# Five PSUM banks divided otherwise between the maxima and the scores of an attention kernel

## The edit

Two constants change. They set the number of tensors `mx_bank` and `st_bank` and the distance of the waits in MX (`mx_read >= no - MX_BANKS + 1`) and ST (`exp_done >= no + f.tiles - ST_BANKS`, where `f.tiles` is 2 for self and cross, 1 for text and camera). The order of the steps on every engine does not depend on them and stays.

```diff
 P_RING = 2
-ST_BANKS = 3
-MX_BANKS = 2
+ST_BANKS = 2
+MX_BANKS = 3
 MISC_BANKS = 2
```

## What the kernel has to compute

```python
def _attn(x, ctx, wq, wk, wv, wo, bo, heads):
    ...
    sim = jnp.einsum('bhid,bhjd->bhij', q, k) * scale
    a = jax.nn.softmax(sim, axis=-1)
    out = jnp.einsum('bhij,bhjd->bhid', a, v)
    out = out.transpose(0, 2, 1, 3).reshape(b, n, heads * dh)
    return out @ wo + bo
...
h1 = _ln(x, n1_g, n1_b)
x = _attn(h1, h1, q1, k1, v1, o1_w, o1_b, heads) + x
h2 = _ln(x, n2_g, n2_b)
x = _attn(h2, context, q2, k2, v2, o2_w, o2_b, heads) + x
h3 = _ln(x, n3_g, n3_b)
proj = h3 @ ff_w1 + ff_b1
a, g = jnp.split(proj, 2, axis=-1)
ff = a * jax.nn.gelu(g, approximate=False) @ ff_w2 + ff_b2
return ff + x
```

## Where the time went without the edit

| | |
|---|---|
| time, median of 3 runs | 857.45 us (857.33 to 863.43) |
| the profiled execution, its own time | 854.92 us |
| its span in the profile | 853.1 us |
| granted TensorE clock, mean | 0.977 |
| TensorE busy | 771.5 us (90%) |
| VectorE busy | 588.9 us (69%), of it the maxima 412.2 us, 683 ns each |
| ScalarE busy | 528.6 us (62%), of it the exponentials 357.2 us |
| chain that ended last | PE 66%, DVE 19%, ACT 8%, issue 5% |

### Profiler output for the unedited kernel

One profiled execution on the slowest core, in us unless ns is written; L12 is line 12 of the kernel. 1 busy time (PEld: TensorE's weight loads), 2 busy tenths in 40 slices (PEclk: granted clock), 3 DMA queues, 4 the chain that ended last, 5 costly groups with the idle time before them and its releaser, 6 DMA issues.

```text
span 853.1 us, 24589 instructions
## 1 busy us (share of the span) xinstructions
PE 771.5 (90%) x10074; PEld 404.1 (47%) x10074; DVE 588.9 (69%) x1227; ACT 528.6 (62%) x1069; POOL 265.7 (31%) x295
## 2 busy tenths in 40 slices
PE   8779999889898888989999999989899998999996
PEld 6434444444343334444444444445445565555554
DVE  7676776658777776676767676767438657777772
ACT  4236666646555666767676666767766655656654
POOL 6653565652344211131221122131414312111111
PEclk9969999989899999999999999999999999999999
DMA  6552434333334121111111111110333333444410
GB/s 140 147 151 75 131 106 114 80 116 85 99 95 122 38 66 37 36 42 37 37 45 48 49 47 51 37 26 19 86 87 100 92 99 110 130 119 126 134 33 16
DMA packets 65771, 68.40 MB, mean 80 GB/s; under 512 B 16088, under 2 KB 59740, under 8 KB 63932
## 3 DMA queue, kind: packets, MB, share of 16 engines
q1 hardware_dynamic: 64988, 66.04, 28.0%
q10 hardware_dynamic: 672, 0.80, 0.3%
HBM read 46.61 MB, written 19.78 MB: 78 GB/s over the span
## 4 chain that ended last, share of the span: by engine, by line
PE 66%; DVE 19%; ACT 8%; issue 5%; POOL 1%; DMA 0%; ACTq 0%; DVEq 0%; POOLq 0%
PE misc L886 26%; PE o_bank L1138 14%; PE mx_bank L1082 11%; DVE neg_max L1376 10%; PE st_bank L1113 9%; ACT probs L1297 3%; DVE rest L1352 2%; PE misc L897 1%; ACT hT L1192 1%; PE misc L1149 1%; PE misc L1060 1%; PE misc L1061 1%; DVE x_sb L1358 1%; PE misc L1094 1%; DVE ctx_sb L1438 1%
## 5 line engine op out<-in xcount | busy, mean ns | idle before, releaser
L1376 DVE TENSOR_REDUCE neg_max<-mx_bank 128x1 f32<-128x512 f32 (+3 forms) x640 | 412.2, 683 | 166.1 <-PE mx_bank L1082 165.1
L1297 ACT ACTIVATE probs<-st_bank 128x512 f32<-128x512 f32 (+1 forms) x672 | 357.2, 570 | 176.0 <-PE st_bank L1113 174.1
L1082 PE MATMUL mx_bank<-k_rows,q_rows 48*128 48x256 bf16 (+2 forms) x768 | 180.5, 346 | 29.6 <-DVE neg_max L1376 25.5
L1138 PE MATMUL o_bank<-probs,v_rows 128*32 128x256 f32 (+2 forms) x2688 | 177.4, 380 | 1.1 <-ACT probs L1297 1.0
L1113 PE MATMUL st_bank<-q_rows,k_rows 64*128 64x256 bf16 (+1 forms) x1216 | 150.2, 278 | 12.1 <-ACT probs L1297 10.8
L1082 PEld LDWEIGHTS mx_bank<-k_rows,q_rows 48*128 48x128 bf16 (+1 forms) x768 | 49.8, 95 | 122.2 <-DVE neg_max L1376 90.4
L1113 PEld LDWEIGHTS st_bank<-q_rows,k_rows 64*128 64x128 bf16 (+1 forms) x1216 | 58.6, 98 | 101.1 <-issue 49.5
L1138 PEld LDWEIGHTS o_bank<-probs,v_rows 128*32 128x32 f32 (+1 forms) x2688 | 74.9, 111 | 61.3 <-issue 29.0
L886 PE MATMUL misc<-hT,w_ff 128*32 128x256 f32 x1280 | 77.4, 381 | 3.2 <-ACT hT L1192 3.2
L1510 POOL TENSOR_TENSOR ff_buf<-ff_buf 128x1280 f32<-128x1280 f32 x8 | 23.2, 2898 | 120.7 <-DVE ff_buf L1367 120.7
L886 PEld LDWEIGHTS misc<-hT,w_ff 128*32 128x32 f32 x1280 | 39.6, 110 | 31.0 <-ACT hT L1192 5.2
(11 more groups left out here) (132 smaller groups left out, 960.1 us busy)
## 6 DMA issues: line engine op xcount, KB each, us to landing
ctx_scr<-ff_buf SPq DMA_DIRECT2D x16, 384.0 KB, 3.6
k_rows<-ctx_scr SPq DMA_DIRECT2D x16, 240.0 KB
k_rows<-ctx_scr SPq DMA_DIRECT2D x24, 160.0 KB
kc_rows<-xT_scr SPq DMA_DIRECT2D x48, 80.0 KB
k_rows<-ctx_scr SPq DMA_DIRECT2D x8, 480.0 KB
qk_parts<-cakv_scr SPq DMA_DIRECT2D x8, 480.0 KB, 4.1
qk_scr<-qk_parts SPq DMA_DIRECT2D x16, 192.0 KB, 3.0
k_rows<-ctx_scr SPq DMA_DIRECT2D x8, 320.0 KB
```

What stands on the lines that cost most here:

```text
L1082: last = nc.tensor.matmul(mx_bank[no % MX_BANKS][0:n_q, r * f.nk:(r + 1) * f.nk], q_of(f, b)[row:row + f.rows, slot, q0:q0 + n_q], k_of(f, ...
L1138: last = nc.tensor.matmul(o_bank[HW * k:HW * (k + 1), half_of * f.nq:(half_of + 1) * f.nq], v_tile(f, b, kt, ks, GH * g + k), probs[0:ks, ...
L1297: nc.scalar.activation(probs[:, u % P_RING, k, 0:2 * f.nq], bank[:, 0:2 * f.nq], ACT.Exp, scale=f.scale).then_inc(exp_done, 1)
L1376: nc.vector.tensor_reduce(neg_max[c % 2][0:f.n_q, col:col + f.per_bank], mx_bank[no % MX_BANKS][0:f.n_q, 0:f.per_bank * f.nk].rearrange("p ...
```

## Expected

The prediction took TensorE, busy 90% of the span with its queue in program order, to bound the kernel where the change acts. 857 - 13 + 37 + 6 = 887 us, less VectorE's catch-up slack, gave 883 us, range 860 to 905 us.

## Measured

Change in run time: +1.8%.

The change made the kernel slower: 876.41 us median of five runs (868.41 to 877.08) against 857.45 us (855.19 to 863.43), a ratio of 1.018 over all runs with a 95% interval of 1.014 to 1.0221. (The two medians alone give 1.022, the upper end of it: slower is certain, slower by more than 2% is not.)

The account below looks back on a forecast made before the run.

Parts of the forecast that it names:

- The cost: Score pairs in self and cross attention wait for both exponentials of the pair before: +37 us longer waits, +6 us new ones.
- The gain: Third maxima bank: fills wait for the third reduction before, not the second; half of TensorE's 25.5 us waits goes, -13 us.
- New waits: Score pairs that follow each other within 1.1 to 1.65 us and did not wait begin to, +6 us.
- The slack that VectorE uses to catch up: Some of the delay is slack in which VectorE's reductions catch up, taking the sum of 887 to 883 us.
- The round trip to ScalarE: From a pair's matmuls to its first exponential 0.43 us; shortest distance between two pairs grows from 1.10 to about 1.65 us.
- Text and camera attention: These write one score bank at a time and lose little; no separate size given.
- The other side: Score pairs mostly far enough apart, second exponential hidden, all 25.5 us removed: about 842 us; faster by over 1% had chance 0.07.

## Review

### Why the prediction was right, and which term was mis-sized

The prediction was slower, 883 us within 860 to 905 us; the kernel went from 857.45 to 876.41 us. Direction, range and mechanism of the cost held. The cost term was too large, its parts were off in both directions, and the gain's size was right in part by luck.

- **Main cause.** Self and cross attention write scores two heads at a time. With three score banks (PSUM banks that ScalarE's exponentials read) such a pair waits for the first exponential of the pair before, with two for both, and TensorE's program order holds everything behind it. With only the score bank taken (two maxima banks) the kernel took 889.46 us, 3.6% more than before, and with only the longer wait in the pairs, all banks as before, 884.63 us. TensorE's matmuls waited 10.8 us on exponentials before, 73.7 us in the changed kernel. The third maxima bank (read by VectorE's reductions) gave less back than that.
- **The gain, forecast as half of the 25.5 us that TensorE's matmuls wait on VectorE's reductions, -13 us.** The size held: the kernels with and without the third maxima bank, both with two score banks, differ by 13.1 us (889.46 - 876.41; 11 to 15 us if each is taken against its own runs of before). How it comes about did not hold in full. Almost the whole direct wait went (25.5 us before, 5.8 us in the changed kernel), as predicted. But the forecast left out that the two maxima fills of a pair can now run side by side: between the same two kernels the busy time of these matmuls fell from 179.3 to 147.3 us, and the waits on exponentials rose from 47.5 to 73.7 us. A larger gain was mostly lost again at the score pairs, so that half of 25.5 us came out is partly luck.
- **The cost, forecast as +43 us.** This is the term that was mis-sized: the score bank alone cost 30.0 us (889.46 - 859.42, the median of before in that comparison). The forecast took 102 waits, 79 of weight loads and 23 of matmuls, and let each grow by two thirds of an exponential, +37 us. But both rows can list the same fill, so 102 is no number of pairs. In the traces TensorE stood idle for over 0.1 us before only 26 pairs, and with the bank taken alone that idle time grew by 12.0 us.
- **New waits, forecast as +6 us within that.** Too few: with the bank taken alone 45 further pairs began to wait, and the idle time before pairs that had not waited grew by 22.5 us. The two errors pull in opposite directions, and the first was the larger.
- **The slack that VectorE uses to catch up, forecast as -4 us.** With the score bank taken alone TensorE's matmuls waited 19.3 us on reductions, against 25.5 us before: 6.2 us less, near the forecast.
- **The round trip to ScalarE.** The forecast put the shortest distance of two pairs at about 1.65 us; the changed kernel shows 1.56 us, of which ScalarE is empty for 0.48 us. But that emptiness is the smaller part. When the changed kernel filled the two banks of a pair one head after the other, each with its own wait, ScalarE ran four exponentials in 2.18 us without a gap, and the kernel still took 871.9 us. What costs is TensorE standing until the second exponential is done.
- **What the forecast left out.** In 75 of 240 pairs ScalarE's list has evictions (copies of other results out of PSUM) between the two exponentials. With three score banks they hardly hold up a score pair: TensorE idled 0.8 us before the pairs that follow those 75. With two they lengthen TensorE's hold, and that idle time became 23.6 us; in one place the distance from pair to pair was 2.14 us instead of 1.56 us. Moved behind the pair, they brought the changed kernel to 866.8 us, 8 to 10 us less, while the same move made the kernel before 8 us slower (866.5 us against 858.4 us). With that order the two divisions of the banks take the same time. So the measured difference hangs on an order of ScalarE that suits three score banks; why that order helps the kernel before is shown only in part.
- **Text and camera attention, forecast to lose little.** That held. They issue one bank at a time; the second block's stretch went from 222.3 to 225.0 us in the profiled executions, and to 227.9 us with the score bank taken alone.
- **The other side, forecast as 842 us.** It needed pairs far enough apart for the second exponential to hide. They are often not: 121 of TensorE's matmuls waited for an exponential in the changed kernel where 23 did before.

The Trainium skill, "TensorEngine Tiling (Array Packing)", "Gotcha 1: PSUM Pressure", says that row tiling puts different row tiles into different banks and so raises the pressure on PSUM. The traces agree as far as they go: a pair in two row groups fills two banks at once and this kernel waits until both are free, and before one such pair of the changed kernel TensorE stood idle for 0.96 us. No run here lets two row groups share a bank. The Trainium skill's "Perfetto Trace Analysis", "Matmuls", advises that independent matmul groups rotate through banks, so that reading one overlaps the next group's matmuls. The runs agree: here the unit of that rotation is the pair, two banks give one unit and no overlap between pairs, and going from three banks to two cost 30 us.

### What to carry to other kernels

Count banks in units of what one issue fills: here a producer that fills two at a time has no lead at all with two banks. Price a lost bank by the in-order engine's own waits, not by those of its prefetches, and by its busy time together with them: with the score bank taken alone TensorE's waits on exponentials and reductions grew by 30.5 us for 30.0 us measured, but in the changed kernel they grew by 43.2 us for 19.0 us, as the maxima fills ran side by side and were busy 33.2 us less. Look at what else stands in the consumer's list between the two reads, since a longer wait takes all of it in. When two rings share one memory, a gain on one can be bought on the other; compare both waits in the stage where they fall, and try the order of the work again with the new depths.

### What was not expected of the hardware

- Alternating a score pair's four matmuls between the two row groups of TensorE saved nothing measurable: issued one head after the other the kernel before took 859.64 us against 859.42 us (ratio 0.9968 to 1.0016). On the chain of both traces four such matmuls mostly take 0.33 us.
- Two maxima fills in two row groups took 0.38 us together when both banks were free, and 0.38 and 0.39 us one by one when the second had to wait. So a bank that comes free late costs the overlap as well as the wait, and the profile shows the lost overlap as busy time (180.5 us against 147.3 us).
- The granted clock differs between executions of one program, and the time with it: the changed kernel took 868.41 us at a mean of 0.992 and 877.08 us at 0.978. So two profiled spans of this kernel are not compared to better than that 1% without their clocks.
